# Attention scores in two stationary halves of 64 columns, and near pieces of the low banks ahead of the third far part

### What does this kernel compute?

```python
def _mha(xq, xkv, w_in, b_in, w_out, b_out, bias):
    ...
    scores = jnp.einsum('bhqd,bhkd->bhqk', q, k) / jnp.sqrt(jnp.asarray(hd, xq.dtype))
    scores = scores + bias[None]
    attn = jax.nn.softmax(scores, axis=-1)
    out = jnp.einsum('bhqk,bhkd->bhqd', attn, v)
```

### Which lines change?

`first_pass` and the far parts of `exponents` issue two matmuls of up to 64 stationary columns for each bank, in place of four of up to 32. In `exponents` the near pieces move into the loop over banks: those of banks 0 and 1 are issued after the far part of bank 1 and ahead of that of bank 2, and those of bank 2 after its far part. Operands, waits and the near pieces' own size (32 columns) stay. With 121 rows the halves have 64 and 57 columns.

```diff
+HALF = 64
...
-                for i in range(4):
-                    height = min(SUB, rows - SUB * i)
-                    last = nc.tensor.matmul(a_ps[SUB * i:SUB * i + height, n % A_BANKS, 0:w], m.queries[j][0:NPROD, KT * t + SUB * i:KT * t + SUB * i + height],
+                for i in range(2):
+                    height = min(HALF, rows - HALF * i)
+                    last = nc.tensor.matmul(a_ps[HALF * i:HALF * i + height, n % A_BANKS, 0:w], m.queries[j][0:NPROD, KT * t + HALF * i:KT * t + HALF * i + height],
                                             m.keys[j][0:NPROD, CH * c:CH * c + w], start=True, stop=True)
...
-                    for i in range(4):
-                        height = min(SUB, rows - SUB * i)
-                        far = nc.tensor.matmul(b_ps[SUB * i:SUB * i + height, c, 0:CW[c]], m.keys[j][0:ROWS, KT * t + SUB * i:KT * t + SUB * i + height],
+                    for i in range(2):
+                        height = min(HALF, rows - HALF * i)
+                        far = nc.tensor.matmul(b_ps[HALF * i:HALF * i + height, c, 0:CW[c]], m.keys[j][0:ROWS, KT * t + HALF * i:KT * t + HALF * i + height],
                                                m.queries[j][0:ROWS, CH * c:CH * c + CW[c]], start=True, stop=not any(x[0] == c for x in near), skip_group_check=True)
...
-                for n, (c, i, a, z, w0) in enumerate(near):
-                    height = min(SUB, rows - SUB * i)
-                    ends = not any(x[0] == c for x in near[n + 1:])
-                    add = nc.tensor.matmul(b_ps[SUB * i:SUB * i + height, c, a - CH * c:z - CH * c], m.turn_in[0:NEAR_ROWS, i, 0:height], m.band[j][:, w0:w0 + z - a],
-                                           start=False, stop=ends, skip_group_check=True)
...
+                    for n, (b, i, a, z, w0) in enumerate(near):
+                        if (b < LOW) != (c < LOW) or c not in (LOW - 1, NC - 1):
+                            continue
+                        height = min(SUB, rows - SUB * i)
+                        ends = not any(x[0] == b for x in near[n + 1:])
+                        add = nc.tensor.matmul(b_ps[SUB * i:SUB * i + height, b, a - CH * b:z - CH * b], m.turn_in[0:NEAR_ROWS, i, 0:height], m.band[j][:, w0:w0 + z - a],
+                                               start=False, stop=ends, skip_group_check=True)
+                        if b < LOW and not any(x[0] < LOW for x in near[n + 1:]):
+                            add.then_inc(low_in, 1)
+                        if b >= LOW and n == len(near) - 1:
+                            add.then_inc(high_in, 1)
```

### What does the profiler show before the change?

The page is one execution under the profiler, slowest core; times in us unless marked ns, Lnnn a source line. Parts: engine busy times, 40 slices in busy tenths (PEclk is TensorE's granted clock), DMA queues, the critical chain, the costliest instruction groups (busy, mean ns, idle before and its releaser), DMA issues. The chain is left out here.

```text
span 658.4 us, 19857 instructions; the slowest of 8 cores (649.2 to 658.4 us)
## 1 busy us (share of the span) xinstructions
PE 585.1 (89%) x8297; PEld 282.6 (43%) x8297; DVE 491.1 (75%) x1529; ACT 388.0 (59%) x580; POOL 25.0 (4%) x53
## 2 busy tenths in 40 slices
PE   7269898999999899997999999999987599699776
PEld 3124233344444343443434434434434244488536
DVE  3857988899899699995999999999810333599341
ACT  4442665666676466674767666667687054388320
POOL 4200000000000000000000000000000005000000
PEclk9655599999999899997999999999999599899767
DMA  6683335164153232523315344210000311321000
GB/s 176 159 198 81 86 90 125 31 143 100 51 133 74 78 69 77 140 61 85 83 45 120 61 129 122 55 42 6 5 5 1 92 62 33 92 79 63 1 0 4
DMA packets 28227, 50.38 MB, mean 77 GB/s; under 512 B 12998, under 2 KB 19594, under 8 KB 26202
## 3 DMA queue, kind: packets, MB, share of 16 engines
q1 hardware_dynamic: 27482, 48.82, 29.9%
q10 hardware_dynamic: 656, 0.29, 0.3%
HBM read 41.78 MB, written 6.07 MB: 73 GB/s over the span
## 5 line engine op out<-in xcount | busy, mean ns | idle before, releaser
L767 DVE CUSTOM_DVE_ANT_0 p_bank<-p_bank,strip 121x484 f32<-121x484 f32 (+2 forms) x576 | 360.4, 690 | 42.4 <-PE p_bank L442 41.8
L650 ACT ACTIVATE work<-p_bank 121x968 f32<-121x968 f32 x192 | 187.6, 977 | 144.0 <-PE p_bank L474 129.4
L442 PE MATMUL p_bank<-keys,queries 72*32 72x484 bf16 (+5 forms) x2304 | 177.5, 393 | 16.6 <-issue 6.0
L465 PE MATMUL p_bank<-queries,keys 111*32 111x484 bf16 (+3 forms) x2304 | 163.7, 377 | 7.2 <-ACT work L650 5.1
L491 PE MATMUL p_bank<-work,values 121*32 121x361 f32 (+1 forms) x1536 | 158.5, 474 | 1.1 <-issue 1.1
L442 PEld LDWEIGHTS p_bank<-keys,queries 72*32 72x32 bf16 (+2 forms) x2304 | 69.7, 99 | 122.0 <-issue 61.0
L652 ACT ACTIVATE work<-p_bank 121x476 f32<-121x476 f32 x192 | 108.0, 563 | 0.0
L465 PEld LDWEIGHTS p_bank<-queries,keys 111*32 111x32 bf16 (+2 forms) x2304 | 50.8, 95 | 119.5 <-ACT work L650 53.2
L767 DVE DVE_READ_ACCUMULATOR2_ANT tops<- 121x1 f32 (+1 forms) x576 | 80.4, 140 | 0.0
L474 PE MATMUL p_bank<-band,turn_in 108*32 108x284 bf16 (+19 forms) x1088 | 60.1, 250 | 0.3 <-issue 0.3
L491 PEld LDWEIGHTS p_bank<-work,values 121*32 121x32 f32 (+1 forms) x1536 | 45.3, 112 | 14.7 <-issue 7.0
(11 more groups left out here) (240 smaller groups left out, 412.3 us busy)
## 6 DMA issues: line engine op xcount, KB each, us to landing
strip<-in_line SPq DMA_DIRECT2D x16, 1311.6 KB
queries<-d_qp SPq DMA_DIRECT2D x15, 203.1 KB
keys<-d_kp SPq DMA_DIRECT2D x15, 203.1 KB
t_krows<-d_kc SPq DMA_DIRECT2D x14, 203.1 KB
t_cbias<-in_cross_line SPq DMA_DIRECT2D x4, 564.1 KB
d_step<-step_rows SPq DMA_DIRECT2D x12, 135.4 KB
keys<-d_step SPq DMA_DIRECT2D x16, 101.5 KB
w<-in_w SPq DMA_DIRECT2D x6, 256.0 KB, 12.4
```

The lines of the kernel that those rows point to most:

```text
L442: last = nc.tensor.matmul(a_ps[SUB * i:SUB * i + height, n % A_BANKS, 0:w], m.queries[j][0:NPROD, KT * t + SUB * i:KT * t + SUB * i + height],
L465: far = nc.tensor.matmul(b_ps[SUB * i:SUB * i + height, c, 0:CW[c]], m.keys[j][0:ROWS, KT * t + SUB * i:KT * t + SUB * i + height], m.quer ...
L650: nc.scalar.activation(out[:, 0:CH * LOW].rearrange("p (c x) -> p c x", c=LOW), b_ps[0:rows, 0:LOW, 0:CH], ACT.Exp).then_inc(low_exp, 1)
L767: nc.vector.tensor_tensor_reduce(out=block_ps, in0=block_ps, in1=m.strip[i][0:rows, x0:x0 + w], scale=1.0, scalar=-3e38, op0=ALU.add, op1= ...
```

### How long did it take before?

| | |
|---|---|
| time, median of 3 runs | 659.71 us (655.0 to 661.43) |
| profiled execution | 660.24 us |
| its span, slowest core (core 4) | 658.4 us (cores from 649.2) |
| TensorE matmuls, busy | 585.1 us, 89%, x8297 |
| TensorE weight loads, busy | 282.6 us, 43%, x8297 |
| VectorE, busy | 491.1 us, 75% |
| ScalarE, busy | 388.0 us, 59% |
| first pass, matmuls (L442) | x2304, 177.5 us, 393 ns each |
| far parts, matmuls (L465) | x2304, 163.7 us, 377 ns each |
| near pieces, matmuls (L474) | x1088, 60.1 us, 250 ns each |
| `multiply`, matmuls (L491) | x1536, 158.5 us, 474 ns each |
| VectorE on the first pass (L767) | 360.4 us, 42.4 idle before it |
| ScalarE's long exponential (L650) | 187.6 us, 144.0 idle before it |

### What did the forecast say?

A ScalarE-TensorE loop was taken to set 2.13 us a tile; freeing it gives some 27 us, cut by VectorE's waits to 14 to 18, plus 2 or 3 in the last head: 659.7 - 17 = about 643; predicted 644 us, 633 to 659.

### Did it help?

Run time went up by 8.3%.

The changed kernel takes 713.71 us (median of 4 runs, 710.59 to 715.12) against 660.25 us before (655.0 to 661.43). The ratio is 1.083, with a 95% interval of 1.076 to 1.091: 53 us slower, where 16 us faster were forecast. The profiled execution's slowest core has a span of 712.5 us.

A forecast was written before the change was run, and what follows sets the result against it.

The forecast's parts named there:

- a loop between ScalarE's long exponential and TensorE: In tiles with low near pieces: sets the 2.13 us period; moving the third far part out takes about 0.26 us off.
- the forecast 1.95: Period in us allowed for a tile with near pieces once TensorE's own sequence sets it, against 2.13 before.
- The sum was 17 us: Whole kernel: 14 to 18 us after VectorE's waits, plus 2 or 3 in the last head; 659.7 - 17 = about 643.
- struck off a part for waits: VectorE's 30.2 us of waits for TensorE between 100 and 470 us: 12 us left in place, giving 14 to 18.
- halves in place of quarters ... I count nothing for it.: Both passes: matmuls halve, but a bank's four quarters already run side by side, so no gain counted.
- The strongest rival: Four 64/32-column changes a tile drain the array, 0.07 us each: 2.2 us a tile, 672 us; slower by over 1% 0.14.

### Why was the prediction wrong?

**What sets the period before was right.** The forecast said that a loop between ScalarE's long exponential and TensorE sets 2.13 us a tile, and that near pieces ahead of the third far part free it. The new order alone, with quarters everywhere, took 649.4 us against 657.3 us for the kernel before beside it (ratio 0.988, 0.983 to 0.993). In seven of the twelve tiles of a head the time from one long exponential to the next fell from 2.10 to 2.13 us to 1.94 to 2.06 us (medians over the heads), close to the forecast 1.95.

**The size of that gain was too high for the whole kernel.** The sum was 17 us and the new order alone brought 8. The forecast took 0.17 us off ten of twelve tiles, 27 us in all (its own 2.13 and 1.95 us make that 0.18 and 29), and struck off a part for waits. The traces show a part that goes the other way: once in each head VectorE works out the shifts of the next head, TensorE waits for it, and the time between two long exponentials grows there from 2.62 to 2.91 us; the one behind it grows from 1.77 to 1.98 us. By the medians of its twelve tiles a head gains only 0.8 us, 13 us in 16 heads. Averaged over the runs, the mean core gained 10 us and the slowest one 8, as the cores of the new order lie further apart (12 us against 10). Why they do is open.

**The step that failed: "halves in place of quarters ... I count nothing for it."** That is true of the halves and false of their neighbours. A wide matmul costs what the narrow ones cost: three banks of the first pass take 0.63 us in halves and 0.61 us in quarters. But the near pieces and `multiply` stay 32 columns wide, so TensorE now changes between 64 and 32 columns four times in a tile, and each change costs 0.12 us. This is the main cause of the slower time. Without changes of width the kernel takes 649.4 us in the new order (657.3 us in the old one), with two in a tile 673.0 us (one wide bank, new order) or 673.2 us (six wide banks, old order), with four 705.0 us (two wide banks) or 713.7 us (six). The number of changes sets the time and the number of wide banks hardly does: where cores with four changes got the full clock by 86 us, they took 459.8 us from the first long exponential to the last with six wide banks, and 462.5 and 463.5 us with two. The last two tiles of each head in the changed kernel say the same from inside: with two changes they take 2.19 us, the others with four 2.44 us.

**The new order and the halves work against each other.** Putting near pieces between far parts is free when all are 32 columns wide, and adds two changes of width when the far parts are 64 wide. Each part alone moves the kernel by -8 us and by +16 us; together they make it +53 us.

**The strongest rival was the right one, at too low a price.** The forecast named exactly this, four changes of width that let the array drain, at an assumed 0.07 us each, which gave 2.2 us a tile and 672 us. The price was a guess. It measures 0.12 us: in a stretch with three changes in a row, weight loads start at 343.30, 343.62 and 343.94, 0.32 us apart where a bank needs 0.20. The Trainium skill, "TensorEngine Tiling (Array Packing)", Key Properties, says that changing the tiling mode drains TensorE. By that rule every one of the four changes should hold the next loads back until the running matmuls are done, and the trace agrees in this: loads that start 0.20 us ahead of their matmuls within one width start together with them behind a change. Whether the array is empty by then it can't tell. The records of the matmuls ahead end 0.07 us after these loads start (338.71 against 338.64 in the changed kernel), and a matmul's recorded end is modelled.

**The price stood in the trace before, in a stretch that the forecast passed over.** In the last head the decoder's score matmuls, 100 stationary columns wide (not 64, but also another width), follow `multiply` with its 32. From the timeline of the kernel before:

```profile
481.57 0.78 PE L491 MATMUL p_bank<-work,values 121*32 121x361 f32 x8
...
482.28 0.78 PEld L393 LDWEIGHTS p_bank<-s_k,s_qh 128*100 128x100 f32 x8 [0.59 <-issue]
482.28 0.95 PE L393 MATMUL p_bank<-s_k,s_qh 128*100 128x100 f32 x8
```

`multiply` takes 0.71 us there, as in the changed kernel with its 0.71 to 0.75, against the 0.61 us ahead of narrow matmuls, and the loads behind it start with their matmuls after 0.59 us of idle. At 0.10 us or more, four changes bring a tile to at least 1.95 + 0.40 = 2.35 us, far over the 2.13 us before. A slower kernel could be forecast from this without a run.

**A second loss was not foreseen: the full clock comes later.** Before, every core is first granted the full clock at 82 to 84 us. In the changed kernel that comes between 82 us (the core with a span of 690.1 us) and 126 us (712.5 us). Until then the late core's TensorE is at half clock, though it reads as busy for all 10.00 us of each window from 90 to 120 us. A tile takes 4.43 us there in place of 2.44. Those 44 us hold 10 tiles of 4.43 us, so they cost 10 x 1.99 = about 20 us; the stretch of the exponentials is 17.6 us longer on the late core (477.4 against 459.8 us). With quarters in the first head and halves after it, all cores had the full clock from 85 us on, and the kernel took 696.4 us, its slowest core now another. Of those 17 us less, 3 to 6 are the twelve cheaper tiles and the rest, 8 to 14, the clock. What delays the clock was not settled, and the number of changes alone does not tell it: the last core had it by 86 us without changes in the new order, by 90 us with two changes and six wide banks, by 98 us with two changes and one wide bank, and by 96 us with four changes and two wide banks.

So the loss is, roughly: 8 us won by the order; about 50 us lost to the changes at full clock (696.4 us against 649.4 us, and 3 to 6 us for the twelve tiles that were spared); and some 11 us lost to the late clock. These were timed on three occasions on which the kernel before took 656.7 to 660.3 us, so the parts add up to 53 us only within 3 us or so. That the four changes, 0.49 us a tile and 94 us in 192 tiles, cost only about 50 us is because the kernel without them doesn't run at TensorE's 1.95 us: VectorE and waits between heads hold it at 2.14 us on average (408.0 us over 191 tiles), and two tiles in twelve have only two changes.

### What carries over to other kernels?

Before making matmuls of one place wider or narrower, list the stationary widths in the order in which TensorE issues them, and count the changes: in this kernel each costs 0.12 us, more than half of the 0.20 us that a bank of 484 columns takes. Fewer instructions are no gain where the narrow ones already run side by side; here 2304 matmuls fewer came with 69 us more busy time. Try a reordering and a change of width apart, because each may undo what the other relies on.

### What did the runs show of the hardware?

- A change of stationary width between 64 and 32 columns costs 0.10 to 0.13 us at full clock, in either direction, and weight loads are not started ahead across it. Within one width four quarters or two halves of 484 columns both take 0.20 to 0.21 us.
- A change leaves no idle time in the profile: TensorE reads as busy for 100.00 of 100 us in the changed kernel, from 200 to 300 us. It shows only in the loads ("0.39 <-issue" before them, and the same start as their matmuls). The releaser named there can mislead: ahead of the first pass it is "<-DVE tops", where VectorE had released the bank more than 2 us earlier.
- The time at which the full clock is granted differs from core to core of one run by up to 44 us, and in the changed kernel the core that got it last was the slowest.
